# A round of a graph layer on VectorE: sums in 129 columns, two checks, fill flags in the root's bias

### Which function is being tuned?

```python
# layer 0, on h = relu(layernorm(x))
adj0 = A * (y @ y.T)                       # A: 0/1, y: one-hot labels, 16 classes
adj0 = adj0 / maximum(sum(abs(adj0), axis=1, keepdims=True), 1e-12)
x = x + 0.9 * (adj0 @ h) + 0.1 * h0
# layer 1, on h = relu(layernorm(x))
support = concatenate([h, A @ h], axis=1)  # (5000, 256)
x = x + relu(support @ weight + bias)
```

### What does the change do?

- The sum of a tile is formed in 129 PSUM columns: for each block of nodes one matmul with the high half and the ones (129 columns), then one with the low half (128 columns) that accumulates onto the same columns. VectorE adds it in one instruction where it had two.
- The entries are checked in two instructions of 2,500 columns a tile, where there were four of 1,250; their places in VectorE's order move.
- Places of the list that hold no node had their gain multiplied by a flag of 0 in each tile. Now the root's bias is about 1e30 there, computed once for each part of the list.
- The count of fit entries (`check_listed`) and its matmul come before the final results; in the last three tiles no check is left for the end.

```diff
-    PIECES = 4
+    PIECES = 2
...
                     for b in range(SIDE):
                         j = q * SIDE + b
-                        last = nc.tensor.matmul(sum_ps[g % 2][:, 0:SUM], masked[0:ROWS, n % MASKED, b * G:b * G + P],
-                                                first[0:ROWS, j, :], start=j == 0, stop=j == TILES - 1)
+                        for width, cols in ((F + 1, slice(F, SUM)), (F, slice(0, F))):
+                            last = nc.tensor.matmul(sum_ps[g % 2][:, 0:width], masked[0:ROWS, n % MASKED, b * G:b * G + P],
+                                                    first[0:ROWS, j, cols], start=j == 0 and width > F,
+                                                    stop=j == TILES - 1 and width == F)
...
                 support_tile(LISTED - 1)
+                pe.wait_ge(bad_ready, 1)
+                nc.tensor.matmul(verdict_ps, bad[:, 7:8], ones[:, 0:1],
+                                 start=True, stop=True).then_inc(bad_summed, 1)
                 for a in range(OWN_TILES):
...
-                pe.wait_ge(bad_ready, 1)
-                nc.tensor.matmul(verdict_ps, bad[:, 7:8], ones[:, 0:1],
-                                 start=True, stop=True).then_inc(bad_summed, 1)
...
                 def root_tile(g):
                     act.wait_ge(tile_varied, g + 1)
-                    nc.scalar.activation(spread[0:G, 0:1], moments[0:G, 1:2], ACT.Sqrt, bias=eps[0:G],
+                    act.wait_ge(biases_ready, part_of(g) + 1)
+                    nc.scalar.activation(spread[0:G, 0:1], moments[0:G, 1:2], ACT.Sqrt, bias=unfilled[0:G, g:g + 1],
                                          scale=1.0 / SCALE ** 2).then_inc(tile_rooted, 1)
...
-                    nc.vector.tensor_scalar(filled[0:G, at:at + n], listed[0:G, at:at + n], float(N), None, ALU.is_lt)
+                    link(nc.vector.tensor_scalar(unfilled[0:G, at:at + n], listed[0:G, at:at + n], float(N), HUGE, ALU.is_ge, ALU.mult))
+                    nc.vector.tensor_scalar(unfilled[0:G, at:at + n], unfilled[0:G, at:at + n], LN_EPS / SCALE ** 2, None,
+                                            ALU.add).then_inc(biases_ready, 1)
...
-                    link(nc.vector.scalar_tensor_tensor(out=x1[0:G, s, :], in0=sums[0:G, 0:F], scalar=norm[0:G, 0:1],
-                                                        in1=x1[0:G, s, :], op0=ALU.mult, op1=ALU.add))
-                    nc.vector.scalar_tensor_tensor(out=x1[0:G, s, :], in0=sums[0:G, F:2 * F], scalar=norm[0:G, 0:1],
+                    nc.vector.scalar_tensor_tensor(out=x1[0:G, s, :], in0=sums[0:G, 0:F], scalar=norm[0:G, 0:1],
                                                    in1=x1[0:G, s, :], op0=ALU.mult, op1=ALU.add).then_inc(x1_ready, 1)
...
                     link(nc.vector.reciprocal(gain[0:G, 0:1], spread[0:G, 0:1]))
-                    link(nc.vector.tensor_tensor(gain[0:G, 0:1], gain[0:G, 0:1], filled[0:G, g:g + 1], ALU.mult))
...
-                check(0, 1)
-
                 v.wait_ge(own_rooted, 1)
                 invert(slice(0, OWN_TILES), own_inverted)
                 hot_part(1)
                 check_places()
-                check(0, 2)
-                check(0, 3)
+                check(0, 1)
                 finish_list(1)
                 for g in range(1, LISTED - 2):
                     check(g, 0)
                     start_tile(g - 1)
                     norm_tile(g - 1)
-                    check(g, 1)
                     add_tile(g - 1)
                     measure_tile(g - 1)
-                    check(g, 2)
+                    check(g, 1)
                     invert_tile(g - 1)
-                    check(g, 3)
                     if g == OWN_CHECK_AT:
                         check_own()
                     if g == LABEL_CHECK_AT:
                         check_labels()
 
-                checks = [(g, i) for g in (LISTED - 2, LISTED - 1) for i in range(PIECES)]
                 for g in range(LISTED - 3, LISTED):
                     start_tile(g)
                     norm_tile(g)
                     add_tile(g)
                     measure_tile(g)
-                    check(*checks.pop(0))
+                    if g < LISTED - 1:
+                        check(g + 1, 0)
                     invert_tile(g)
                     if g < LISTED - 1:
-                        check(*checks.pop(0))
-                for g, i in checks:
-                    check(g, i)
+                        check(g + 1, 1)
+                check_listed()
 
                 v.wait_ge(result_cleared, 1)
                 for a in range(OWN_TILES):
...
-                check_listed()
```

More of the change, by code:

```diff
@@ L59, in listed_path @@
     OTHER = OTHER_ROOT ** 2
+    HUGE = 1e30
     ROUND = 1.5 * 2.0 ** 23
@@ L124, in listed_path @@
         b_row = sb("b_row", [1, F])
-        junk = sb("junk", [P, CHUNK * OWN], F8)
+        junk = sb("junk", [P, 2 * HALF], F8)
         stats = sb("stats", [P, TILES, 6])
@@ L146, in listed_path @@
         listed = sb("listed", [P, LISTED])
-        filled = sb("filled", [P, LISTED])
+        unfilled = sb("unfilled", [P, LISTED])
         index = sb("index", [P, LISTED], U32)
@@ L216, in listed_path @@
         codes_ready = sem("codes_ready")
+        biases_ready = sem("biases_ready")
         x_loaded = [sem(f"x_loaded{k}") for k in range(X_PIECES)]
@@ L610, in count_own @@
                         act.wait_ge(own_counted, c)
-                    nc.scalar.activation(junk[0:ROWS, :], chunk(c)[0:ROWS, :].bitcast(U32), ACT.Sign,
+                    nc.scalar.activation(junk[0:ROWS, 0:CHUNK * OWN], chunk(c)[0:ROWS, :].bitcast(U32), ACT.Sign,
                                          accum_out=some_own[0:ROWS, c:c + 1], saturate=False).then_inc(own_counted, 1)
@@ L906, in norm_tile @@
                     v.wait_ge(summed, (g + 1) * GROUPS)
-                    link(nc.vector.tensor_scalar(norm[0:G, 0:1], sum_ps[g % 2][0:G, SUM - 1:SUM], L1_EPS, SCALE / (1.0 - ALPHA),
+                    link(nc.vector.tensor_scalar(norm[0:G, 0:1], sum_ps[g % 2][0:G, F:F + 1], L1_EPS, SCALE / (1.0 - ALPHA),
                                                  ALU.max, ALU.mult))
```

### What does the profiler show before the change?

The page is one execution under the profiler, slowest core; times in us unless marked ns, Lnnn a source line. Parts: engine busy times, 40 slices in busy tenths (PEclk is TensorE's granted clock), DMA queues, the critical chain, the costliest instruction groups (busy, mean ns, idle before and its releaser), DMA issues.

```text
span 223.8 us, 5378 instructions; the slowest of 8 cores (218.3 to 223.8 us)
## 1 busy us (share of the span) xinstructions
PE 193.7 (87%) x1964; PEld 155.1 (69%) x1964; DVE 186.2 (83%) x531; ACT 146.7 (66%) x303; POOL 98.1 (44%) x114
## 2 busy tenths in 40 slices
PE   0969498969999996969999999997999969999860
PEld 0313266858889785857888988886888848898540
DVE  3512989997999599999699999999999999857970
ACT  2087369677991294564888987884887667897110
POOL 8104447086875820745355655562555432000100
PEclk9985769758999887699999999999999979999966
DMA  6999999972999999987969999999999997200010
GB/s 146 348 303 328 315 341 324 242 312 45 323 269 330 318 310 343 332 327 259 356 207 345 302 308 318 353 333 316 353 309 339 315 346 261 101 3 1 0 48 17
DMA packets 8050, 58.46 MB, mean 261 GB/s; under 512 B 1409, under 2 KB 1666, under 8 KB 3507
## 3 DMA queue, kind: packets, MB, share of 16 engines
q0 software_dynamic: 5520, 40.73, 54.2%
q1 hardware_dynamic: 2482, 17.18, 23.9%
q10 hardware_dynamic: 18, 0.18, 0.4%
HBM read 62.01 MB, written 0.33 MB: 279 GB/s over the span
## 4 chain that ended last, share of the span: by engine, by line
DVE 37%; PE 27%; issue 16%; POOL 6%; ACT 5%; DMA 4%; POOLq 0%; ACTq 0%; DVEq 0%
DVE junk L890 13%; PE psum L514 9%; PE psum L498 5%; PE psum L459 5%; DMA raw<-raw 4%; DVE masked_own L775 3%; PE psum L522 3%; DVE stats L758 3%; DVE row_hot L820 2%; ACT raw L628 2%; PE psum L407 2%; DVE x L918 2%; PE psum L444 1%; DVE stats L923 1%; ACT junk L611 1%
## 5 line engine op out<-in xcount | busy, mean ns | idle before, releaser
L514 PE MATMUL psum<-first,masked 125*128 125x257 f16 x600 | 95.3, 282 | 0.3
L671 ACT ACTIVATE masked<-psum 125x500 fp8e4<-125x500 f32 x150 | 81.0, 590 | 18.3 <-PE psum L498 16.7
L890 DVE SCALAR_TENSOR_TENSOR junk<-raw 125x1250 fp8e4<-125x1250 f32 x60 | 89.5, 1507 | 0.1
L498 PE MATMUL psum<-moving,raw 128*128 128x125 bf16 x600 | 59.3, 223 | 5.5 <-ACT moving L665 3.6
L514 PEld LDWEIGHTS psum<-first,masked 125*128 125x128 fp8e4 x600 | 53.9, 101 | 7.3 <-ACT masked L671 2.0
L498 PEld LDWEIGHTS psum<-moving,raw 128*128 128x128 bf16 x600 | 47.7, 103 | 12.9 <-ACT moving L665 4.6
L1128 POOL DMA_INDIRECT raw<-adj_rows,half_index x30 | 33.7, 1122 | 44.2 <-PE psum L498 30.2
L418 PE MATMUL psum<-first,masked_own 125*128 125x128 f16 (+1 forms) x400 | 32.6, 240 | 0.0
L418 PEld LDWEIGHTS psum<-first,masked_own 125*128 125x128 fp8e4 x400 | 28.4, 109 | 4.4 <-issue 0.8
L1144 POOL TENSOR_TENSOR second<-wide,second 125x128 f16<-125x128 f32 x15 | 11.2, 746 | 34.3 <-ACT second L687 31.1
L407 PE MATMUL psum<-raw 96*128 96x512 bf16 (+1 forms) x80 | 19.6, 334 | 6.9 <-DVE masked_own L775 5.5
(11 more groups left out here) (146 smaller groups left out, 215.0 us busy)
## 6 DMA issues: line engine op xcount, KB each, us to landing
ring<-at_own SPq DMA_DIRECT2D x5, 1562.5 KB, 21.8
raw<-at_own SPq DMA_DIRECT2D x2, 1562.5 KB, 29.7
x_all<-x_nodes SPq DMA_DIRECT2D x4, 640.0 KB, 18.7
at_keep<-at_own SPq DMA_DIRECT2D x1, 1562.5 KB, 11.6
raw<-y_t SPq DMA_DIRECT2D x1, 625.0 KB, 6.2
raw<-adj_rows,half_index POOLq DMA_INDIRECT x30, 12.3
x<-h_own SPq DMA_DIRECT2D x1, 320.0 KB, 42.0
ring<-y_nodes SPq DMA_DIRECT2D x1, 320.0 KB, 11.9
```

The costliest lines, as they stand in the source:

```text
L498: last = nc.tensor.matmul(bank_of("group", n)[0:m, b * G:(b + 1) * G], raw16[:, g % SLOTS, j * ROWS:j * ROWS + m], moving[:, g % 2, :], st ...
L514: last = nc.tensor.matmul(sum_ps[g % 2][:, 0:SUM], masked[0:ROWS, n % MASKED, b * G:b * G + P], first[0:ROWS, j, :], start=j == 0, stop=j ...
L671: nc.scalar.activation(masked[0:ROWS, n % MASKED, 0:GROUP], bank_of("group", n)[0:ROWS, 0:GROUP], ACT.Relu, saturate=False).then_inc(maske ...
L890: nc.vector.scalar_tensor_tensor(out=junk[0:G, k % 2 * PART:(k % 2 + 1) * PART], in0=entries, scalar=1.0, in1=entries, op0=ALU.is_equal, o ...
```

### How long did it take before?

| what | value |
|---|---|
| time, median of three runs | 227.58 us (227.06 to 228.2) |
| the profiled execution's own time | 225.54 us |
| its span (slowest core, core 3) | 223.8 us |
| spans of the eight cores | 218.3 to 223.8 us |
| TensorE busy, whole span | 193.7 us (87%) |
| VectorE busy, whole span | 186.2 us (83%) |
| ScalarE busy, whole span | 146.7 us (66%) |
| VectorE busy in 120 to 145 us | 24.37 of 25 us |
| granted TensorE clock in 120 to 145 us, in 170 to 190 us | 1.00, 0.91 |
| DMA engines' busy share and rate in 120 to 145 us | 0.97, 319 GB/s |
| chain piece of 4 turning matmuls (L498), of 4 summing matmuls (L514), at full clock | 0.22 us, 0.45 us |
| a check of a quarter row (L890), x60 | 1,507 ns mean |
| an LDWEIGHTS of L514 in 120 to 180 us, mean | 98 ns |

### Faster or slower?

Slower: a run takes 2.1% more time than it did.

The changed kernel takes 231.22 us (median of four runs, 229.52 to 232.44) against 227.32 us before: a ratio of 1.021, with a 95% interval of 1.016 to 1.027. It is slower. The spans of the profiled execution are 222.1 to 229.4 us, where they were 218.3 to 223.8 us.

A forecast was written before the change was run, and what follows sets the result against it. VectorE bounds the middle rounds at 7.85 us, then TensorE at about 7.6 us. Savings 2 (middle) + 1 (slack against extra checks) - 1 (TensorE-led rounds) + 1.3 (ahead) + 2.3 (end) = 5.6 us, giving 222.0 us (219.2 to 225.2).

The forecast's parts named there:

- VectorE's round of 7.1 us and what is taken from it: Rounds that VectorE leads: 7.85 us less 0.73 us for one addition, the flag product and two check starts, about 7.1 us.
- TensorE's round of 7.6 us with 40 more matmuls: Main rounds: 40 more short matmuls at some 5 ns each add about 0.2 us to 7.42 us; TensorE then leads.
- Over the eight middle rounds this gives 2 us: Eight middle rounds, VectorE-led before and TensorE-led after: 0.25 us saved in each, 2 us in all.
- the merging of the checks: VectorE's rounds: four checks merged into two save two read-outs and starts, about 0.07 us each.
- the milder limit that was named: Gathers: their engines, 97% busy at 319 GB/s, could limit the gain; no size in us given.
- 1.3 us ahead of the rounds: Before the main rounds: one 1.4 us check leaves the chain before the second list, and one addition goes: about 1.3 us.
- 2.3 us at the end: After the last measurement: check gone 0.95 us, addition and flags 0.6 us, fit's sums ahead of results 0.8 us.
- The count ahead of the results: At the end: the fit's sums, moved ahead of the final results, save another 0.8 us.
- The way to a slower end that was named: TensorE's split matmuls: unhidden loads of 98 ns each add up to 3.9 us a round; about 275 us, or 232 us.

### Why was the prediction wrong?

The forecast was 222.0 us (219.2 to 225.2) by 5.6 us saved; measured were 3.9 us lost, 231.22 against 227.32 us.

- **Main cause.** Two parts of the change cost more than the rest won. One is the half-row checks, VectorE's tests of 2,500 gathered columns at a time. A GpSimd instruction that starts during a check on VectorE stands still until it ends, so that on the slowest core a gather's issue took up to 3.54 us in place of 1.59 us. GpSimd's busy time between 110 and 180 us went from 36.8 to 60.0 us, it fell behind TensorE, which waited for it 4.7 us on the slowest core, and the seven middle rounds took 60.6 us (58.3 us before). With each check cut into two pieces in its own place, and nothing else touched, they took 56.8 us. The other is the new order in the last three tiles, which put all eight quarters of checks (or their four halves) ahead of the last tile's sums: made alone in the kernel before, it cost 1.4% (229.41 against 226.73 us, mean span 2.3 us more).
- **What the half-row checks are worth in time** depends on the rest. With the bias undone in both, quarter checks between the steps in place of half-row checks took the mean span from 3.3 to 0.3 us over the kernel before. With the bias kept, cutting the checks in their place brought 1.4 us of mean span, and spreading them brought none (225.5 against 225.4 us). In the kernel before, half-row checks with the new end order made it 1.5% slower, no more than the end order alone, and the middle rounds stayed at 58.5 us: TensorE waited at most 0.7 us for a low half there. Its rounds were 7.7 to 7.9 us, which may have left GpSimd the room that rounds of 7.1 us did not; no run here shows that by itself. The sums, alone, made the kernel 1.4% faster. The parts don't add up exactly, since each waits behind another.
- **VectorE's round of 7.1 us and what is taken from it:** right, 7.11 us.
- **TensorE's round of 7.6 us with 40 more matmuls:** right in kind, too large: 7.47 us against 7.42 us, 0.05 us in place of 0.2 us.
- **"Over the eight middle rounds this gives 2 us":** this step failed. It took the larger of VectorE's and TensorE's rounds and left out GpSimd, whose instructions take part in the round and depend on the length of VectorE's; the merging of the checks was booked only as a saving of 0.07 us each. With the sums changed alone the rounds did take 7.47 us, and 2 us were left at the last tile, as TensorE then waited 4.5 us for gathers on core 0 (0.4 us before). That is the milder limit that was named, the gathers at 97% of their engines. So with short checks the round was right, and the gathers kept part of it back; with long checks GpSimd turned the gain into a loss of 2.3 us.
- **1.3 us ahead of the rounds:** the check of 1.4 us and the addition of 0.38 us that were named for it are 1.8 us together. More was won there and lost before it. From the end of the own sums to tile 3 the means over the cores went from 49.1 to 46.4 us, but the own sums ended 2.0 us later. That comes with the bias: with the bias alone undone they ended at 71.1 us in place of 73.3 us, and in the four kernels with the bias they ended at 72.9 to 73.4 us, in the seven without it at 70.7 to 72.1 us. About one microsecond can be followed: its second instruction and the codes behind it met GpSimd and took 1.12 and 1.09 us in place of 0.16 and 0.15 us, and the first gather left 11.7 us after the list's copy, not 10.8 us. How that becomes two isn't explained. Made alone, the bias gained nothing (229.37 against 228.75 us, mean span 1.4 us more), though it takes 0.2 us off each round.
- **2.3 us at the end:** 0.7 us came. The inversion does follow the root at once:

```profile
213.41 0.18 DVE L929 BATCH_NORM_AGGREGATE moments<-stats 125x2 f32<-125x6 f32 x1
213.95 0.16 DVE L933 RECIPROCAL gain<-spread 125x1 f32<-125x1 f32 x1 [0.36 <-ACT spread L681]
```

  (VectorE of the slowest core after; before, the two stood 1.48 us apart.) GpSimd then made the low half at 215.25 us, but the chain of waits stays on TensorE:

```profile
212.22 0.74 PE psum L526 x4
212.96 0.27 PE psum L573 x2
...
216.84 0.71 PE psum L575 x2
217.55 1.17 PE psum L526 x4
```

  The products' first halves (L573 and L575, 4.6 us of it) stand in TensorE's order between the last tile but one and the last. Before, they ended at 211.9 us and the last low half at 212.37 us, 0.5 us apart, so at most that much of the saving on the last tile's chain could come through. The count ahead of the results did what was booked for it: from the last result's start to the verdict's copy it is 0.5 us where it was 1.4 us, 0.9 us less (0.8 us forecast). And nothing was booked for the checks that moved from the very end into the last rounds, which cost 2.1 us there.
- **The way to a slower end that was named,** loads of the split matmuls that aren't hidden, didn't come about (7.47 us a round). The time ended on that side by another way.

What stays open: with quarter checks, flags and the old end order the kernel is at 1.002 of before (0.998 to 1.006), where the sums alone had 0.986. The order ahead of the first round is the one part that the two differ in; whether it costs the rest, or the slowest core's own phase on that chip, wasn't told apart.

### What carries over to other kernels?

Before two VectorE instructions are merged into one of double length, look at what GpSimd issues beside them: the start that is saved (0.07 us here) is paid for by every gather that meets the longer one (up to 1.3 us more, as a check took 2.75 us in place of 1.45 us). It isn't always a loss: the same merge in the kernel before left the middle rounds at 58.5 us (58.3 us before). Where GpSimd gives out the gathers, its round belongs in the sum beside TensorE's and VectorE's. Work that was left for the end isn't free to move forward: it was filling time in which another engine led, and moved into the last rounds it delays the last tile's own chain.

### What did the runs show of the hardware?

- A GpSimd instruction that starts during a check on VectorE stands still until the check ends. A gather's issue of 0.99 us took 3.54 us beside a check of 2.74 us. A check cut into two back to back let GpSimd in between them: the same issue then took 1.91 us.
- The other way it depends on the GpSimd instruction. Behind a TENSOR_TENSOR of 1.26 us a VectorE instruction on 4 columns took 1.12 us in place of 0.16 us. Behind the issue of a gather VectorE isn't held up: in the changed kernel 120 checks began while a gather was being issued and took 2.76 us in the median, where 108 with no GpSimd instruction running at their start took 2.75 us.
- Two matmuls of 129 and 128 columns that add onto the same PSUM columns with the same weights cost nearly what one of 257 columns does: in the chain of waits 0.46 us for eight against 0.45 us for four.
- A standstill of TensorE can cost twice, but doesn't always. On core 0 the granted clock fell to 0.50 after 2.23 us without work, and eight matmuls took 1.07 us in place of 0.62 us; on core 1, in the same round, it stayed at 1.00 after 2.37 us without work. The round took 12.0 us on the one and 10.2 us on the other.
